# Two cross-attention layers with mixtures of experts: another order of the attention's steps

## The edit

In both attention stages the lows of batch b+1 are turned at the end of step b, into bank 4, 5 or 7 (bank 1 before), and copied after the exponentials; the whole of the turned scores then waits for that copy. An output is turned a step later, into bank 1, and projected a step later, into bank 2 or 3. TensorE's loop ends after step 15, and the rest stands behind it in a line. In layer 0 the key and query units of blocks 1 to 3 are copied out raw by ScalarE into a new tile `unit_raw` of SBUF, from which VectorE rotates them, and turned rows come ahead of the key unit of the same step. In layer 1 the second block of the context is loaded before the summed rows are waited for, the maxima of batch 0 are taken before the statistics of block 2, and the normalized rows of block 1 are turned behind these maxima. The deviation of the third block for the expert stage moves behind the last exponential. GpSimd's two passes over the first expert weights are spread over steps 12 and 13. What is left out at "..." is the new tile and semaphore, two other banks for turned rows, a helper of GpSimd cut in two, and a wait moved.

```diff
...
@@ -220,8 +221,8 @@
         K0, K1, Q0, Q1, V0, V1, X0, X1 = "k0", "k1", "q0", "q1", "v0", "v1", "x0", "x1"
 
         PLAN = [{0: ((1, K0), (1, K1)), 1: ((1, Q0), (1, Q1)), 2: ((1, V0), (1, V1)),
-                 3: ((2, K0), (2, X0)), 4: ((2, K1), (2, X1)), 5: ((2, Q0), (2, Q1)), 6: ((2, V0), (2, V1)),
-                 7: ((3, K0), (3, X0)), 8: ((3, K1), (3, X1)), 9: ((3, Q0), (3, Q1)), 10: ((3, V0),), 11: ((3, V1),)},
+                 3: ((2, X0), (2, K0)), 4: ((2, X1), (2, K1)), 5: ((2, Q0), (2, Q1)), 6: ((2, V0), (2, V1)),
+                 7: ((3, X0), (3, K0)), 8: ((3, X1), (3, K1)), 9: ((3, Q0), (3, Q1)), 10: ((3, V0),), 11: ((3, V1),)},
                 {0: ((1, Q0), (1, V1)), 1: ((1, Q1),), 2: ((2, X0), (2, X1)),
                  3: ((2, K0),), 4: ((2, K1),), 5: ((2, Q0), (2, Q1)), 6: ((2, V0), (2, V1)),
                  7: ((3, K0), (3, X0)), 8: ((3, K1), (3, X1)), 9: ((3, Q0), (3, Q1)), 10: ((3, V0),), 11: ((3, V1),)}]
@@ -242,6 +243,13 @@
             for pair in PLAN[l].values():
                 if (m, item) in pair:
                     return 4 + pair.index((m, item))
+
+        def low_bank(l, b):
+
+            return (4, 5, 7)[len(items_of(l, b - 1))] if b else 1
+
+        def wo_bank(b):
+            return 3 if b == B - 2 else 2
 
         HALF = UNITS // 2
         STEPS = 2 * NBLK
@@ -314,6 +322,8 @@
                     sp.dma_start(aw_raw[:, i % 2, :], aw[l][:, W_FROM[l][w], :]).then_inc(a[f"aw_in{i % 2}"], 16)
                 sp.dma_start(aw_out[:].rearrange("p k d -> p (k d)"), aw[l][:, OUT_FROM[l], :]).then_inc(a["aw_in2"], 16)
                 if l == 1:
+                    sp.wait_ge(a["ctx_lo"], 1)
+                    sp.dma_start(ctx_raw[:], ctxT[:, :, N:2 * N]).then_inc(a["ctx_in"], 16)
                     for q in range(2):
                         sp.wait_ge(TS[f"y_out{q}"], 32 * ((TILES + 1 - q) // 2))
                     for n in range(NBLK):
@@ -322,7 +332,7 @@
                 if l == 0:
                     later_constants()
 
-                for n in range(NBLK - 1):
+                for n in range(l, NBLK - 1):
                     sp.wait_ge(a["ctx_lo"], n + 1)
                     sp.dma_start(ctx_raw[:], ctxT[:, :, n * N + N:n * N + 2 * N]).then_inc(a["ctx_in"], 16)
                 if l == 0:
...
@@ -536,9 +552,11 @@
                                 rotate(m, item)
                     if l == 0 and b == 11:
                         split_routers()
+                    if b == 12:
+                        pool.wait_ge(a["turn"], 12)
+                        unit_high(f, 0, 0, 768 * JT[l])
                     if b == 13:
-                        pool.wait_ge(a["turn"], 12)
-                        split_unit(f, 0, 0, 768 * JT[l])
+                        unit_low(f, 0, 0, 768 * JT[l])
                 pool.wait_ge(a["turn"], B)
                 split_unit(f, 0, 1, 768 * JT[l])
                 if l == 0:
@@ -691,9 +709,17 @@
                             nc.scalar.activation(q_half[:, m % 2, 1, h, :], src, ACT.Identity, bias=q_bias[:, h:h + 1],
                                                  scale=quarter_col[:, h:h + 1]).then_inc(a["q1set"], 1)
 
+                def raw_out(m, item):
+                    u = unit_no(l, m, item)
+                    act.wait_ge(a["proj"], u + 1)
+                    if u >= 6:
+                        act.wait_ge(a["rope"], 3 * (u - 2) + 2)
+                    nc.scalar.activation(unit_raw[:, u % 2, :], bank[unit_bank(l, m, item)][:],
+                                         ACT.Copy).then_inc(a["raw"], 1)
+
                 def low_copy(b):
                     act.wait_ge(a["lowT"], b + 1)
-                    nc.scalar.activation(low_row[:, b % 2, :], bank[1][:, 0:P], ACT.Copy).then_inc(a["lowcopy"], 1)
+                    nc.scalar.activation(low_row[:, b % 2, :], bank[low_bank(l, b)][:, 0:P], ACT.Copy).then_inc(a["lowcopy"], 1)
 
                 def exponential(b, r):
                     act.wait_ge(a["turn"], b + 1)
@@ -706,49 +732,52 @@
 
                 def output_turned_copy(b):
                     act.wait_ge(a["oT"], b + 1)
-                    nc.scalar.activation(oT[:, b % 2].rearrange("p k t -> p (k t)"), bank[7][:, 0:KT * P],
+                    nc.scalar.activation(oT[:, b % 2].rearrange("p k t -> p (k t)"), bank[1][:, 0:KT * P],
                                          ACT.Copy).then_inc(a["ocopied"], 1)
 
                 def attend():
                     low_copy(0)
-                    for b in range(B + 2):
+                    for b in range(B):
+                        if b in ((3, 5), (1, 4))[l]:
+                            normal(2 * l, 2 + b // 4)
+                        if b in (14, 15):
+                            normal(2 * l + 1, b - 14)
+                        exponential(b, 0)
+                        exponential(b, 1)
+                        if b >= 1:
+                            output_copy(b - 1)
                         if b >= 2:
                             output_turned_copy(b - 2)
-                        for m, item in items_of(l, b - 1):
-                            if l == 0 and item in (Q0, Q1):
-                                unit_out(m, item)
-                        if b in ((3, 5), (1, 4))[l]:
-                            normal(2 * l, 2 + b // 4)
-                        if b in (14, 15, B):
-                            normal(2 * l + 1, b - 14)
-                        if b < B:
-                            exponential(b, 0)
-                            exponential(b, 1)
-                        if 1 <= b <= B:
-                            output_copy(b - 1)
-                        if b < B:
-                            exponential(b, 2)
-                            exponential(b, 3)
-                        if b + 1 < B:
-                            low_copy(b + 1)
-                        if b in ((2, 6), (0, 6))[l]:
-                            context_high(2 + b // 4)
+                        if l == 0 and (b // BLK + 1, Q0) in items_of(l, b - 1):
+                            unit_out(b // BLK + 1, Q0)
+                        exponential(b, 2)
+                        exponential(b, 3)
+                        if l == 0 and (b // BLK + 1, Q1) in items_of(l, b - 1):
+                            unit_out(b // BLK + 1, Q1)
                         for m, item in items_of(l, b):
                             if l == 1 and item in (K0, K1, Q0, Q1):
                                 unit_out(m, item)
                             elif item in (X0, X1):
                                 high(2 * l, m, [(X0, X1).index(item)])
+                            elif item in (K0, K1, Q0, Q1):
+                                raw_out(m, item)
+                        if b + 1 < B:
+                            low_copy(b + 1)
+                        if b in ((2, 6), (0, 6))[l]:
+                            context_high(2 + b // 4)
                         if l == 0 and b == 0:
                             deviation(0, 2)
                             deviation(0, 3)
                         if b == 12:
                             deviation(2 * l + 1, 0)
                             deviation(2 * l + 1, 1)
-                        if b == 14:
-                            deviation(2 * l + 1, 2)
-                        if b == B:
-                            high(2 * l + 1, 0)
-                            high(2 * l + 1, 1)
+                    deviation(2 * l + 1, 2)
+                    output_copy(B - 1)
+                    output_turned_copy(B - 2)
+                    high(2 * l + 1, 0)
+                    output_turned_copy(B - 1)
+                    normal(2 * l + 1, 2)
+                    high(2 * l + 1, 1)
 
                 if l == 0:
                     root_table()
@@ -771,16 +800,17 @@
                     for item in (K0, K1):
                         unit_out(0, item)
                     context_high(1)
+                    root_table()
                     deviation(2, 0)
                     normal(2, 0)
+                    act.wait_ge(s_vset, 3)
+                    high(2, 0)
                     for item in (K0, K1):
                         unit_out(1, item)
-                    act.wait_ge(s_vset, 3)
-                    high(2, 0)
+                    for item in (Q0, Q1):
+                        unit_out(0, item)
                     deviation(2, 1)
                     normal(2, 1)
-                    for item in (Q0, Q1):
-                        unit_out(0, item)
                     high(2, 1)
                     deviation(2, 2)
                     deviation(2, 3)
@@ -1139,10 +1169,14 @@
                             dve.wait_ge(a["kk"], 2 * m + r + 1)
                         else:
                             dve.wait_ge(a[f"q{r}set"], 2 * m)
+                    flat = src[:]
+                    if m:
+                        dve.wait_ge(a["raw"], u - 3)
+                        flat = unit_raw[:, r, :]
```

(165 more changed lines are left out.)

## What the kernel has to compute

```python
# attention of layer 0; layer 1 has no rotation, scales q by 0.25 and adds a mask over keys
q = (query @ Wq.T + bq).reshape(B, S, H, D).transpose(0, 2, 1, 3)      # 16 batches, 128 rows, 16 heads of 16
k = (key @ Wk.T + bk).reshape(B, S, H, D).transpose(0, 2, 1, 3)
v = (value @ Wv.T + bv).reshape(B, S, H, D).transpose(0, 2, 1, 3)
q = _apply_rope(q, cos, sin)
k = _apply_rope(k, cos, sin)
scores = jnp.einsum('bhsd,bhtd->bhst', q, k) / math.sqrt(D)
attn = jax.nn.softmax(scores, axis=-1)
out = jnp.einsum('bhst,bhtd->bhsd', attn, v)
return out.transpose(0, 2, 1, 3).reshape(B, S, E) @ Wo.T + bo
...
x = x + _L0_xattn_ref(_layernorm(x, axis=-1), ctx_1024, ctx_1024, ...)
x = x + _L0_ffn_ref(_layernorm(x, axis=-1), ...)
x = x + _L1_xattn_ref(_layernorm(x, axis=-1), ctx_1024, mask_BxS2_ff1, ...)
x = x + _L1_ffn_ref(_layernorm(x, axis=-1), ...)
```

## Where the time went without the edit

| | |
|---|---|
| time, median of 3 | 1009.05 us (1008.99 to 1009.49) |
| profiled execution | 1007.46 us, span 1005.6 us |
| busy: TensorE (PE), VectorE (DVE), ScalarE (ACT), GpSimd (POOL) | 883.6, 653.1, 483.2, 376.3 us |
| mean granted TensorE clock | 0.951 |
| 50 to 200 us, most of attention 0: PE, DVE, ACT, POOL busy | 125.5, 96.8, 92.9, 52.4 us of 150 |
| 500 to 550 us, start of attention 1: PE busy, clock | 28.2 us of 50, 0.78 |
| 550 to 700 us, most of attention 1: PE, DVE, ACT, POOL busy | 133.4, 85.0, 99.8, 33.9 us of 150 |
| chain that ended last | PE 65%, DVE 11%, ACT 7%, POOL 5%, DMA 4% |

### Profiler output for the unedited kernel

How to read it: one execution, slowest core, us unless ns; L and a number is a source line. 1 busy time by engine, 2 the same in 40 slices (tenths; PEclk the granted TensorE clock), 3 DMA queues, 4 the chain that set the end, 5 groups by cost and what they waited for, 6 DMA issues and landing times.

```text
span 1005.6 us, 20968 instructions
## 1 busy us (share of the span) xinstructions
PE 883.6 (88%) x7941; PEld 766.4 (76%) x7941; DVE 653.1 (65%) x1367; ACT 483.2 (48%) x800; POOL 376.3 (37%) x390
## 2 busy tenths in 40 slices
PE   4688887984799999999945899979899999999997
PEld 4566765672689999999944678757688888888886
DVE  6766674660357777777757555745976666666666
ACT  3565458530236776676624666586222222222221
POOL 4242335057205888888641223130121212121210
PEclk9699999995799999999987999999999999999998
DMA  6019110014235788888660000110000000000002
GB/s 203 22 34 271 69 69 2 1 64 153 99 116 167 212 226 237 244 214 230 171 163 29 23 3 2 33 33 1 17 28 20 28 19 22 25 19 28 16 1 84
DMA packets 46112, 85.43 MB, mean 85 GB/s; under 512 B 6240, under 2 KB 33120, under 8 KB 45920
## 3 DMA queue, kind: packets, MB, share of 16 engines
q0 software_dynamic: 14784, 46.44, 16.7%
q1 hardware_dynamic: 31264, 38.09, 12.7%
HBM read 63.73 MB, written 20.79 MB: 84 GB/s over the span
## 4 chain that ended last, share of the span: by engine, by line
PE 65%; DVE 11%; ACT 7%; issue 7%; POOL 5%; DMA 4%; SPq 0%; DVEq 0%; POOLq 0%; ACTq 0%
PE bank L1353 35%; PE bank L1389 12%; PE bank L1448 4%; DVE low_f L1182 3%; PE bank L1641 3%; PE bank L1536 2%; DMA summed<-y_sb,tile_to 2%; PE bank L1562 2%; POOL summed L456 1%; PE bank L1604 1%; PE bank L1614 1%; DMA ctx_raw<-in_ctxT 1%; DVE xres L1057 1%; PE bank L1342 1%; ACT prob L700 1%
## 5 line engine op out<-in xcount | busy, mean ns | idle before, releaser
L1067 DVE TENSOR_TENSOR hid<-bank,act_sb 128x512 f32<-128x512 f32 x88 | 60.8, 691 | 142.7 <-ACT act_sb L639 129.7
L639 ACT ACTIVATE act_sb<-bank 128x512 f32<-128x512 f32 x88 | 52.6, 598 | 199.9 <-PE bank L1353 165.7
L1353 PE MATMUL bank<-xT_hi,w_hi 128*128 128x512 f32 x352 | 141.5, 402 | 8.1 <-issue 5.3
L1353 PE MATMUL bank<-xT_lo,w_hi 128*128 128x512 f32 x352 | 140.8, 400 | 8.4 <-issue 8.3
L1353 PE MATMUL bank<-xT_hi,w_lo 128*128 128x512 f32 x352 | 140.5, 399 | 5.5 <-issue 5.5
L1057 DVE SCALAR_TENSOR_TENSOR xres<-bank,gate,xres 128x256 f32<-128x256 f32 x320 | 132.7, 475 | 1.0 <-PE bank L1389 1.0
L394 POOL TENSOR_TENSOR w_hi<-w_raw,zero_col 128x768 fp32r<-128x768 f32 (+1 forms) x20 | 31.9, 1595 | 249.5 <-PE bank L1389 241.4
L456 POOL DMA_INDIRECT summed<-y_sb,tile_to x46 | 98.5, 2141 | 26.6 <-issue 12.7
L1353 PE MATMUL bank<-xsT_hi,w_hi 128*128 128x256 f32 x368 | 105.9, 288 | 2.3 <-DVE xsT_lo L1024 1.5
L1389 PE MATMUL bank<-w_hi,hid_hi 128*128 128x256 f32 x352 | 101.6, 289 | 6.6 <-DVE hid_lo L1072 5.8
L1353 PE MATMUL bank<-xsT_hi,w_lo 128*128 128x256 f32 x368 | 102.7, 279 | 0.0
(11 more groups left out here) (204 smaller groups left out, 2186.4 us busy)
## 6 DMA issues: line engine op xcount, KB each, us to landing
w_raw<-in_fw SPq DMA_DIRECT2D x18, 384.0 KB, 3.0
sorted_x<-empty_row SPq DMA_DIRECT2D x2, 2967.0 KB, 20.7
xs<-sorted_x SPq DMA_DIRECT2D x23, 258.0 KB
ctx_raw<-in_ctxT SPq DMA_DIRECT2D x8, 512.0 KB, 4.2
summed<-empty_row SPq DMA_DIRECT2D x1, 2304.0 KB, 26.7
xres<-in_x SPq DMA_DIRECT2D x4, 512.0 KB, 6.5
xn_all<-summed SPq DMA_DIRECT2D x4, 512.0 KB, 5.6
out_x<-xres SPq DMA_DIRECT2D x4, 512.0 KB, 3.0
```

The lines of the kernel that those rows point to most:

```text
L639: nc.scalar.activation(act_sb[:, r, :], bank[2 * r + 1][:], ACT.Silu).then_inc(f["act"], 1)
L1067: nc.vector.tensor_tensor(hid[:, r, :], bank[2 * r][:], act_sb[:, r, :], ALU.mult).then_inc(f["hid"], 1)
L1353: last = nc.tensor.matmul(dst, lh, rh, start=(i == 0), stop=(i == len(pairs) - 1))
```

## Measured

Faster: a run takes 1.6% less time than it did.

The changed kernel takes 992.88 us (median, 990.68 to 993.46) against 1009.02 us beside it: ratio 0.9839, 95% interval 0.982 to 0.9858, so 16 us faster.

The account below looks back on a forecast made before the run. Both attention stages were taken as bound by TensorE with gaps between its dependent pieces. Savings of 8 + 4 + 5 + 4 + 5 less 4 us of costs gave 22 us, so 1009 - 22 = 987 us, range 976 to 999.

Parts of the forecast that it names:

- The early load: Start of layer 1: loading the second context block before the summed rows are waited for saves 2 us.
- The pair of table loads: End of attention, both layers: the sqrt load and the load back to exp, 1.28 us each, go; 5 us saved together.
- The raw copies: Layer 0 attention: with turned rows ahead of key units, they remove TensorE's waits for xT_lo and rope_b; 8 us saved.
- My 4 us for new costs: Attention steps: turned scores wait for the lows' copy, about 0.3 us in some of 30, and ScalarE's copies; 4 us lost.
- Output turns and projections moved a step later: First layer's attention: older batches' work fills TensorE's waits for o_turned and prob, 5.6 and 4.6 us; 4 us saved.
- The lows turned late: Steps without items, both layers: maxima and low parts run beside TensorE's work, 1 us in some six steps; 5 us saved.
- Maxima before the statistics: Start of layer 1: taking the first maxima ahead of statistics, where they started at 549.05 us, saves 2 us.
- The way to the other side: ScalarE's fixed order or VectorE's rotation waiting on raw copies lengthens 30 steps about 1 us each: 1015 us; chance slower 0.08.

## Afterwards

### Why the prediction was right in direction and range, and which terms were off

I forecast 987 us with a range of 976 to 999, by savings of 22 us; measured were 992.88 us and 16 us. So direction and range held, but the sum came within 6 us partly by luck: single terms were off by as much as that or more, and their errors offset each other.

**The gain has two main causes: the table loads gone from between the last exponentials of each attention stage, and the second layer's second context block loaded before the summed rows are waited for.** With a pair of table loads put back there, the changed kernel takes 1004.9 us instead of 992.88, some 13 us more by the ratios to the kernel before; with the load put back behind the rows it takes 1002.43 us, about 8 us more. The largest loss inside the gain is the raw copies, without which it takes 5.6 us less. The three come to 8 + 13 - 6 = 15 us of the 16, but savings taken back one by one need not add up, and each is known to some 2 to 3 us only.

**The early load was mis-sized.** I had given it 2 us, on the argument that the rows' own way through copy, statistics, turn and split takes most of the time of the load. That step failed. Made alone in the old kernel, the early load brought 1009.44 to 1000.55 us (8.7 us); the start of layer 1, from its first key product to step 0, fell by 6.7 us. TensorE's wait for the low part of that block fell from 11.0 to 3.8 us. In the old order ScalarE, which runs in order, stood at that block before it took up the rows, so the rows' way began late for the same reason: the first rows' variances were ready at 526.3 us, but ScalarE waited for the load, made the context's high part until 530.2 us and took their root at 531.5. With the load alone made early the variances were ready at 526.2 us and their root was taken at 526.3.

**The pair of table loads was mis-sized.** I took 1.28 us twice in each layer, 5 us together. Putting the pair back, by a square root of a spare column between the exponentials of steps 14 and 15, raised the two tails, from step 15 to the first expert product, from 17.4 us each to 22.8 and 21.8: 5.4 + 4.4 = 9.8 us. In the first layer TensorE idled 2.8 us for ScalarE and was then granted half its clock, 0.50, for some 6 us. The old kernel shows the same: there TensorE idled 2.6 us behind the loads, and from step 15 to the first expert product its clock was 0.91 on average in both layers; in the changed kernel it is 1.00 in both. Between the old kernel and the changed one the stretch from step 14 on fell by 4.4 and 3.0 us, which is less than 9.8, so what else is new there takes some back; the single parts were not measured. One of them is no term of my sum: in the old step 14 GpSimd's second pass over the expert weights, 3.45 us and ended at 160.90 us, kept it from cutting the last batch's lows, and TensorE waited 1.0 us for them; with the passes spread over two steps it doesn't. The Trainium skill's page "ScalarE: Activation LUTs", section "What ACT_TABLE_LOAD costs", states about 1283 ns for the load and about 1380 ns of drain with each switch. The trace agrees with the first (1.28 us) and shows no second: in the execution with the pair the square root starts 1.29 us after its load did.

**The raw copies were a cost, not a saving.** I had counted 8 us because turned rows come ahead of key units and because the copies free the units' banks. TensorE's waits for the low parts of the turned rows and for the rotation did go (5.0 and 3.9 us), but a wait of 10.6 us for the maxima came, and layer 0 from step 0 to step 11 took 2.8 us more. Without the copies the kernel took 987.07 us, 5.6 us less, and steps 0 to 11 took 97.3 us, against 101.9 in the old kernel. So the rest of the new order is worth some 4.6 us there; turned rows ahead of key units are part of it, as the four steps that have both fell by 2.8 us in all even with the copies. VectorE's product reads its unit and the rotation table, both in SBUF once the unit is copied out. Beside GpSimd's rotation it took 1.75 us instead of 0.75, at the second unit of four pairs, three of them queries. With it the maxima came late, TensorE idled 3.0 us, and its clock fell to 0.50. One such place in the changed kernel, TensorE's products (start us, us):

```profile
95.36 1.86 PE L1645 MATMUL bank<-prob,v_full 128*32 128x128 f32 x32 [3.02 <-DVE low_f L1216]
97.15 0.69 PE L1667 MATMUL bank<-ident,o_sb 128*128 128x128 f32 x2
97.63 1.91 PE L1679 MATMUL bank<-aw_out,oT 128*128 128x256 f32 x4
```

and the same products where VectorE read the bank:

```profile
94.22 1.08 PE L1645 MATMUL bank<-prob,v_full 128*32 128x128 f32 x32
95.24 0.44 PE L1667 MATMUL bank<-ident,o_sb 128*128 128x128 f32 x2
95.51 1.03 PE L1679 MATMUL bank<-aw_out,oT 128*128 128x256 f32 x4
```

The Trainium skill's page "SBUF — State Buffer", section "Who interferes with whom", states that a VectorE instruction with two SBUF inputs contends with a GpSimd instruction that reads SBUF, and that the order of issue decides which of the two blocks. This trace agrees: GpSimd's operation, begun beside a first product, took 1.68 us instead of 1.27, and VectorE's next product ended 0.5 us behind it. My 4 us for new costs had no such term; it had the turned scores' wait for the lows' copy in mind, of which TensorE's waits show 0.5 us in 45 to 190 us and 1.8 in 541 to 700, and ScalarE's load, whose busy time rose only from 483.2 to 485.3 us.

**Output turns and projections moved a step later did what I counted, as far as waits show it.** I gave 4 us for TensorE's waits for the copied output and for the exponentials. In 45 to 190 us they fell from 5.6 to 1.5 and from 4.6 to 4.0 us. No run moved these pieces by themselves, so what the kernel gained by it stays open.

**The lows turned late brought less than I counted, as far as it can be told.** I gave 5 us for the steps without items. The stretch of steps 11 to 13, of which step 11 still makes values, fell from 19.6 to 18.5 us in layer 0 and from 20.0 to 18.8 in layer 1, 2.3 us in all. Step 14 fell from 7.3 and 6.5 us to 4.8 in both layers, but there the table load and GpSimd's pass went too. No run turned the lows early again, so the term is not measured by itself. I had read the room from TensorE alone: a step of 4.8 us is now ScalarE's row of four exponentials, two copies and the lows' copy, and TensorE waits 0.5 us for the last.

**Maxima before the statistics: 2 us forecast, not found.** The start of layer 1 takes 33.3 us in the changed kernel and 32.1 us in the old order with the load made early, and the first maxima start 29.0 us behind its first key product in the one and 28.2 us in the other. No run moved the maxima by themselves, so their own share stays open.

The way to the other side that I named, ScalarE or VectorE's rotation making each of 30 steps about 1 us longer, came true in four steps only: the three behind the query pairs of layer 0, by 2.1 to 2.9 us each and through the slow product of VectorE, and step 0 of layer 1, by 1.7 us, whose cause was not sought.

### What to carry to other kernels

A late load can cost what stands behind it in the engines' fixed orders, and not only the wait that names it: try the earlier request alone first, as that brought 8.7 us here. An interruption of ScalarE on TensorE's path costs its length and can cost nearly as much again at half clock: the pair of table loads held ScalarE for 2.8 us and cost 5.4 and 4.4 us. Moving VectorE's source from a bank of PSUM to SBUF frees the bank but makes VectorE compete with GpSimd; look at what GpSimd reads in that moment.

### What the runs showed of the hardware

- VectorE's product of 128 x 512 with a table took 0.73 to 0.76 us from a bank in four traces, beside GpSimd or not; from SBUF, in the changed kernel, it took 0.73 to 0.75 us, but 1.75 us where it began while GpSimd's 128 x 512 operation ran.
- Idle stretches of TensorE of 2.8 and 3.0 us, where it waited for ScalarE's copy or for the maxima, were followed by a granted clock of 0.50, its level of 1.2 GHz, for some 3 to 6 us. The Trainium skill's page "Perfetto Trace Analysis", section "Matmul Optimizations", says that TensorE scales its power by utilization, so that products should come back to back; the rows here agree.
- One kernel can have two times: with the copies made and not read, two executions took 987 us and two 994.6, while the kernel without the copies stayed within 3 us (986.19 to 989.18). The profiled one, of 994.76 us, shows a clock of 0.50 at 44 to 54 us; whether the 987 us ones lack it was not profiled.
